# A graph-attention and transformer layer on one core: masks of the additive scores moved from TensorE to VectorE, with a new order of the work around them

## What was changed

The masks of both additive scores are no longer added by a TensorE product. VectorE adds them in the instruction that also takes the negated maximum (`tensor_tensor_reduce`, eight of 128x128 in stage A and two in stage B), which replaces its maximum over a whole half; it stores the negated scores, so the exponentials get `scale=-1.0`. On TensorE `v` moves from behind the first qk transposes to between the two head products, ahead of the additive transposes `p_t`; `h_t` moves from bank `b7` to `b6`, and in `b6` `v` now comes ahead of `p_t_1`. ScalarE takes the additive exponentials behind the qk ones, copies `v` behind `wh_0`, and forms `gat2_gp` high at the start of the next iteration. VectorE is ordered accordingly: both qk maxima first, then the low parts, `y2`, and the additive maxima; the additive normalisation comes behind the first qk one.

```diff
--- before.py
+++ after.py
@@ -68,10 +68,10 @@
     ("proj", "b7", "E", "y2_ready"), ("qk_scores_0", "d0", "C", "qk_exp_0"), ("qk_scores_1", "d1", "C", "qk_exp_1"),
-    ("ffn1", "b4", "D", "hid_high"), ("wh2_0", "b5", "B", "wh2_ready_0"), ("h_t", "b7", "D", "h_t_ready"),
+    ("ffn1", "b4", "D", "hid_high"), ("wh2_0", "b5", "B", "wh2_ready_0"), ("h_t", "b6", "D", "h_t_ready"),
     ("ffn2", "b4", "D", "y_ready"), ("wh2_1", "b7", "B", "wh2_ready_1"), ("wh_0", "d0", "A", "wh_ready_0"),
-    ("wh_1", "d1", "A", "wh_ready_1"), ("p_t_0", "b5", "A", "p_t_ready_0"), ("p_t_1", "b6", "A", "p_t_ready_1"),
-    ("qk_probs_t_0", "d0", "C", "qk_pt_ready_0"), ("v", "b6", "C", "v_ready"),
+    ("wh_1", "d1", "A", "wh_ready_1"), ("p_t_0", "b5", "A", "p_t_ready_0"), 
+    ("qk_probs_t_0", "d0", "C", "qk_pt_ready_0"), ("v", "b6", "C", "v_ready"), ("p_t_1", "b6", "A", "p_t_ready_1"),
     ("f2_t", "b4", "B", "f2_t_ready"), ("gat_0", "d1", "A", "gat_ready_0"),
@@ -204,7 +204,7 @@
         qk_pt = sb("qk_pt", [P, RT, OB, G, P])
-        gap = sb("gap", [P, 2])
+        gap = sb("gap", [P, 5])
         qk_sum = sb("qk_sum", [P, RT, OB * G])
@@ -411,10 +411,9 @@
                         by_graph = ps[:].rearrange("p (h b m) -> p b h m", h=2, b=G)
-                        pe.matmul(ps[:], ident_b[:], mask4[:].rearrange("p a n -> p (a n)"), start=True, stop=True)
                         for b in range(G):
                             pe.matmul(by_graph[:, b], f_t[:, b, :], pick_r[:, 2 * hp:2 * hp + 2, :],
-                                      start=False, stop=False, skip_group_check=True)
+                                      start=(b == 0), stop=False, skip_group_check=True)
                         for h in range(2):
@@ -535,6 +534,13 @@
                     wh_product(0)
+                if C:
+                    pe.wait_ge(*read("v", it))
+                    ps = at("v")
+                    for b in range(G):
+                        mm = split_product(ps[:, b * F:(b + 1) * F], chunks(x1_t, lambda t, k: t[:, k, b, :]),
+                                           chunks(wv_w, lambda t, k: t[:, k, :]))
+                    mm.then_inc(pe_done["v_done"], 1)
                 if it.first(1):
@@ -565,13 +571,6 @@
                     qk_probs_transposed(0)
-
...
                 if B:
@@ -607,10 +606,8 @@
                     pe.wait_ge(dve_done["f2_t_ready"], n_b)
-                    pe.matmul(ps[:, 0:G * P], ident_b[:], mask4[:, 0:G, :].rearrange("p a n -> p (a n)"),
-                              start=True, stop=True)
                     pe.matmul(ps[:, 0:G * P], pick2_r[:, 1, :], f2_t[:].rearrange("p b n -> p (b n)"),
-                              start=False, stop=True, skip_group_check=True).then_inc(pe_done["add2_scores_done"], 1)
+                              start=True, stop=True).then_inc(pe_done["add2_scores_done"], 1)
                 if C:
@@ -690,11 +687,18 @@
                     act.wait_ge(prepared["b1_ready"], 1)
-                if A:
-                    for hp in range(HA // 2):
-                        act.wait_ge(pe_done[f"add_scores_done_{hp}"], n_a)
-                        act.activation(flat(add_p[:, 2 * hp:2 * hp + 2], "h b m"), at(f"add_scores_{hp}")[:], ACT.Copy,
-                                       scale=SLOPE).then_inc(act_done[f"slope_{hp}"], 1)
+                def slope(hp):
+                    act.wait_ge(pe_done[f"add_scores_done_{hp}"], n_a)
+                    act.activation(flat(add_p[:, 2 * hp:2 * hp + 2], "h b m"), at(f"add_scores_{hp}")[:], ACT.Copy,
+                                   scale=SLOPE).then_inc(act_done[f"slope_{hp}"], 1)
+
+                if A:
+                    slope(0)
+                if D:
+                    act.wait_ge(dve_done["gat2_ready"], n_d)
+                    act.activation(gat2_gp[0][:], gat2_g, ACT.Copy).then_inc(act_done["gat2_high"], 1)
+                if A:
+                    slope(1)
                 if O:
@@ -710,11 +714,20 @@
                         t = add_p[:, j // G, j % G, :]
-                        a = act.activation(t, t, ACT.Exp, bias=add_max[:, j:j + 1], accum_out=add_sum[:, j:j + 1])
+                        a = act.activation(t, t, ACT.Exp, bias=add_max[:, j:j + 1], scale=-1.0,
+                                           accum_out=add_sum[:, j:j + 1])
                     a.then_inc(act_done[f"add_exp_{hp}"], 1)
 
-                if A:
-                    add_exp(0)
+                def qk_exp(half):
+                    act.wait_ge(dve_done[f"qk_max_{half}"], n_c)
+                    mx = flat(qk_max[:, 2 * half:2 * half + 2], "r j")
+                    sums = flat(qk_sum[:, 2 * half:2 * half + 2], "r j")
+                    for j in range(2 * OB * G):
+                        r, ob, b = 2 * half + j // (OB * G), j // G % OB, j % G
+                        a = act.activation(qk_p[:, r, ob, b, :], at(f"qk_scores_{half}")[:, j * P:(j + 1) * P], ACT.Exp,
+                                           bias=mx[:, j:j + 1], scale=-1.0, accum_out=sums[:, j:j + 1])
+                    a.then_inc(act_done[f"qk_exp_{half}"], 1)
+
                 if D:
@@ -725,26 +738,17 @@
                     a.then_inc(act_done["hid_high"], 1)
-                if A:
-                    add_exp(1)
+                if C:
+                    qk_exp(0)
                 if D:
...
                         .then_inc(act_done["h_t_ready"], 1)
-
-                def qk_exp(half):
...
-                if C:
-                    qk_exp(0)
+                if C:
                     qk_exp(1)
+                if A:
+                    add_exp(0)
+                    add_exp(1)
 
@@ -763,6 +767,11 @@
                     wh_copy(0)
+                if C:
+                    act.wait_ge(pe_done["v_done"], n_c)
+                    act.activation(v_s[:].rearrange("p b h d -> p (b h d)"), at("v")[:], ACT.Copy)\
+                        .then_inc(act_done["v_ready"], 1)
+                if A:
                     for hp in range(HA // 2):
@@ -792,10 +801,6 @@
                     wh_w_high(0)
-                if C:
-                    act.wait_ge(pe_done["v_done"], n_c)
-                    act.activation(v_s[:].rearrange("p b h d -> p (b h d)"), at("v")[:], ACT.Copy)\
-                        .then_inc(act_done["v_ready"], 1)
                 if D:
@@ -823,7 +828,7 @@
                     for b in range(G):
-                        a = act.activation(add2_p[:, b], add2_p[:, b], ACT.Exp, bias=add2_max[:, b:b + 1],
+                        a = act.activation(add2_p[:, b], add2_p[:, b], ACT.Exp, bias=add2_max[:, b:b + 1], scale=-1.0,
                                            accum_out=add2_sum[:, b:b + 1])
@@ -858,9 +863,6 @@
                                    bias=-1.0).then_inc(act_done["gat2_exp"], 1)
-                if B:
-                    act.wait_ge(dve_done["gat2_ready"], n_b)
-                    act.activation(gat2_gp[0][:], gat2_g, ACT.Copy).then_inc(act_done["gat2_high"], 1)
 
@@ -972,16 +974,30 @@
                     dve.wait_ge(prepared["idents_ready"], 2)
-                if A:
-                    for hp in range(HA // 2):
-                        dve.wait_ge(act_done[f"slope_{hp}"], n_a)
-                        p2 = flat(add_p[:, 2 * hp:2 * hp + 2], "h b m")
-                        dve.tensor_tensor(p2, at(f"add_scores_{hp}")[:], p2, ALU.max)\
-                            .then_inc(dve_done[f"leaky_{hp}"], 1)
-                        dve.wait_ge(dve_done[f"leaky_{hp}"], n_a)
-                        dve.tensor_reduce(add_max[:, hp * HA // 2 * G:(hp + 1) * HA // 2 * G],
-                                          add_p[:, 2 * hp:2 * hp + 2].rearrange("p h b m -> p (h b) m"), AX, ALU.max,
-                                          negate=True).then_inc(dve_done[f"add_max_{hp}"], 1)
+
+                def leaky(hp):
+                    dve.wait_ge(act_done[f"slope_{hp}"], n_a)
+                    p2 = flat(add_p[:, 2 * hp:2 * hp + 2], "h b m")
+                    dve.tensor_tensor(p2, at(f"add_scores_{hp}")[:], p2, ALU.max)\
+                        .then_inc(dve_done[f"leaky_{hp}"], 1)
+
+                def add_minus_max(hp):
+                    dve.wait_ge(dve_done[f"leaky_{hp}"], n_a)
+                    dve.memset(gap[:, 2 + hp:3 + hp], 0.0)
+                    for j in range(hp * HA // 2 * G, (hp + 1) * HA // 2 * G):
+                        p = add_p[:, j // G, j % G, :]
+                        d = dve.tensor_tensor_reduce(out=p, in0=p, in1=mask4[:, 0, :], scale=-1.0, scalar=3e38, op0=ALU.add,
+                                                     op1=ALU.min, accum_out=add_max[:, j:j + 1])
+                    d.then_inc(dve_done[f"add_max_{hp}"], 1)
+
+                if A:
+                    leaky(0)
+                if D:
+                    dve.wait_ge(act_done["gat2_high"], n_d)
+                    dve.tensor_tensor(flat(gat2_gp[1][:], "k b n"), flat(gat2_g, "k b n"),
```

(97 more changed lines are left out.)

## The computation

```python
def gat_heads(x, adj, W, a):                    # W: [H, 256, 256]
    Wh = einsum('bnf,hfo->bhno', x, W)
    e = (Wh @ a[:, :O])[:, :, :, None] + (Wh @ a[:, O:])[:, :, None, :]     # "additive" scores
    e = where(e > 0, e, 0.01 * e)
    attn = softmax(where(adj > 0, e, -1e9))
    return einsum('bhnm,bhmo->bhno', attn, Wh)
h = elu(gat_heads(x, adj, W_heads, a_heads))    # 4 heads, concatenated to 1024
g = elu(gat_heads(h, adj, W_out, a_out))        # one head ("additive 2")
y = layernorm(relu(g @ w1 + b1) @ w2 + b2 + g) * gamma + beta
x1 = layernorm(x + y)
q, k, v = x1 @ Wq.T + bq, x1 @ Wk.T + bk, x1 @ Wv.T + bv       # 8 heads of 32
p = softmax(where(adj == 0, -inf, q @ k.T / sqrt(32)))         # "qk" scores
out = layernorm(x1 + (p @ v) @ Wo.T + bo)
```

## The kernel as it stood

| | |
|---|---|
| time, median of 3 | 1139.37 us (1137.47 to 1139.64) |
| profiled execution | 1137.51 us, span 1135.7 us |
| TensorE (PE) busy | 1095.1 us, 96% |
| VectorE (DVE) busy | 909.3 us, 80% |
| ScalarE (ACT) busy | 887.3 us, 78% |
| GpSimd (POOL) busy | 384.3 us, 34% |
| chain that ended last | PE 93%, DVE 3%, ACT 1%, issue 1% |
| granted TensorE clock | 0.988 of full |

### Profiler output for the unedited kernel

How to read it: one execution, slowest core, us unless ns; L and a number is a source line. 1 busy time by engine, 2 the same in 40 slices (tenths; PEclk the granted TensorE clock), 3 DMA queues, 4 the chain that set the end, 5 groups by cost and what they waited for, 6 DMA issues and landing times.

```text
span 1135.7 us, 27187 instructions
## 1 busy us (share of the span) xinstructions
PE 1095.1 (96%) x9686; PEld 1019.2 (90%) x9718; DVE 909.3 (80%) x2738; ACT 887.3 (78%) x2734; POOL 384.3 (34%) x496
## 2 busy tenths in 40 slices
PE   9889999999999999999999999999999999999874
PEld 8779999999999999999999999999999999999763
DVE  4668888888888888888888888888888888888754
ACT  5557887788888778788877878887787888788654
POOL 1333233342323343333334333333433233342421
PEclk8999999999999999999999999999999999999988
DMA  8000010000000000000000000000000000000000
GB/s 280 20 20 14 17 30 29 2 29 29 28 28 28 28 0 28 28 28 28 28 27 1 28 28 28 28 28 16 12 28 28 28 28 28 9 9 20 10 11 29
DMA packets 27875, 32.35 MB, mean 28 GB/s; under 512 B 2694, under 2 KB 23434, under 8 KB 27578
## 3 DMA queue, kind: packets, MB, share of 16 engines
q1 hardware_dynamic: 27184, 31.47, 8.7%
q10 hardware_dynamic: 650, 0.34, 0.1%
HBM read 23.41 MB, written 8.39 MB: 28 GB/s over the span
## 4 chain that ended last, share of the span: by engine, by line
PE 93%; DVE 3%; ACT 1%; issue 1%; DMA 0%; POOL 0%; ACTq 0%; POOLq 0%; DVEq 0%
PE b L392 40%; PE d L392 16%; PE d L589 10%; PE d L563 5%; PE d L448 3%; PE b L670 3%; PE b L649 3%; PE b L548 2%; PE b L416 2%; PE b L623 1%; PE b L604 1%; PE b L419 1%; PE b L502 1%; PE b L414 1%; PE b L659 1%
## 5 line engine op out<-in xcount | busy, mean ns | idle before, releaser
L741 ACT ACTIVATE qk_p<-d,qk_max 128x128 f32<-128x128 f32 x512 | 178.9, 411 | 2.5 <-DVE qk_max L1004 2.5
L907 POOL TENSOR_TENSOR h_res<-h_res,b_r 128x256 f32<-128x256 f32 x64 | 47.1, 756 | 304.2 <-ACT h_res L732 304.2
L884 POOL TENSOR_TENSOR vare<-mv,eps 128x2 f32<-128x2 f32 x96 | 62.1, 647 | 250.6 <-DVE mv L967 250.6
L392 PE MATMUL b<-wo_w_high,gat_gp_high 128*128 128x258 f32 x512 | 145.0, 283 | 1.7 <-issue 1.3
L392 PE MATMUL b<-wo_w_high,gat_gp_low 128*128 128x258 f32 x512 | 144.6, 282 | 0.0
L392 PE MATMUL b<-wo_w_low,gat_gp_high 128*128 128x258 f32 x512 | 144.2, 282 | 0.0
L751 ACT ACTIVATE wh<-d 128x1024 f32<-128x1024 f32 x64 | 65.6, 1025 | 91.6 <-PE d L392 91.6
L1004 DVE CUSTOM_DVE_ANT_0 d<-d,mask 128x128 f32<-128x128 f32 x512 | 130.1, 325 | 2.0 <-issue 2.0
L932 POOL TENSOR_TENSOR gat_gp_low<-gat_g,gat_gp_high 128x1024 fp32r<-128x1024 f32 x32 | 76.2, 2381 | 161.7 <-ACT gat_gp_high L831 161.7
L589 PE MATMUL d<-add_pt,wh 128*128 128x128 f32 x1024 | 128.0, 278 | 2.0 <-ACT wh L751 2.0
L741 ACT ACTIVATION_READ_ACCUMULATOR qk_p<-d,qk_max 128x1 f32 x512 | 129.4, 253 | 0.0
(11 more groups left out here) (186 smaller groups left out, 3565.4 us busy)
## 6 DMA issues: line engine op xcount, KB each, us to landing
x_in<-in_xT SPq DMA_DIRECT2D x32, 256.0 KB, 2.9
x_res<-in_x SPq DMA_DIRECT2D x32, 256.0 KB, 2.9
out_x<-out_s SPq DMA_DIRECT2D x32, 256.0 KB, 2.2
gat_g<-in_W_headsT SPq DMA_DIRECT2D x1, 1024.0 KB, 5.3
wh<-in_W_heads SPq DMA_DIRECT2D x2, 512.0 KB, 9.0
qk_p<-in_W_outT SPq DMA_DIRECT2D x1, 1024.0 KB, 10.9
shared<-in_W_out SPq DMA_DIRECT2D x1, 1024.0 KB, 13.3
qk_pt<-in_w SPq DMA_DIRECT2D x2, 256.0 KB, 9.0
```

The source lines that it names most:

```text
L392: mm = pe.matmul(dst, lhs[a][k], rhs[b][k], start=(k == 0 and i == 0), stop=(k == n - 1 and i == 2))
L741: a = act.activation(qk_p[:, r, ob, b, :], at(f"qk_scores_{half}")[:, j * P:(j + 1) * P], ACT.Exp, bias=mx[:, j:j + 1], scale=-1.0, accum_ ...
L884: pool.tensor_tensor(vare[:], var, eps[:], ALU.add).then_inc(vare_ready, 1)
L907: p = pool.tensor_tensor(h_res[:, b], h_res[:, b], b2_r[:], ALU.add)
```

## Timing with the edit

Slower: a run takes 3.1% more time than it did.

The changed kernel takes 1174.58 us (median of four runs, 1173.23 to 1174.70) against 1139.39 us before: ratio 1.0308, 95% interval 1.0293 to 1.0323. It is 35.2 us slower, where 4 us were forecast.

What follows compares the result with a forecast made beforehand. TensorE, 96% busy, was taken to bound the kernel. New waits of 0.65 us a group (21 us) against a removal near 0.5 us (16 us) left about 4 us more: 1143 us, range 1130 to 1153.

Steps and rivals of the forecast that it cites:

- First step: Whole kernel: TensorE, 96% busy, bounds it; only work taken off it and new waits in its stream count.
- Second step: Mask products on TensorE: removing two whole and one half gains 0.33 to 0.62 us a group, likelier near 0.5.
- Third step: TensorE ahead of the first aggregation: without v to cover the second head product's bank copy, it waits about 0.25 us.
- Fourth step: Second additive transposes: v's copy in their bank costs 0.4 us a group; a late additive normalisation overlaps with it.
- a late normalisation: Additive softmax, ending last on ScalarE: normalisation as late as v's copy, overlapping; on a fuller ScalarE, 1153 us.
- both waits: TensorE, from v's move: 0.25 us before the first aggregation, 0.4 us at the second additive transposes; 0.65 us a group.

## Review

### Why the prediction was wrong

The prediction was 1143 us, with 1130 to 1153 as its range; 1174.6 us were measured. The direction was right, the size not.

**The main cause.** TensorE now waits for the additive normalisation, VectorE's last step of the additive softmax, which the transposes p_t read. It has to be ready when v, the product for the values, is through; it comes 0.82 us later, and with v's and the transposes' starts TensorE takes 3.23 us from v to the end of p_t, where the same products need 2.20 us (v 1.41 us where nothing waits behind it, the transposes 0.79). That is 1.03 us in each of 28 groups, about 29 us, an estimate. Two more waits, 0.43 us for the copy of the second head product and 0.20 us for y2, stand against 0.60 us gained up to ffn2, the second product of the feed-forward part, and 0.10 us by v's new place; by these distances a group is 0.96 us longer, and 0.99 us was measured. Two things hold the normalisation up, one behind the other:

- VectorE comes to it late. Two of its eight mask-and-maximum instructions a group take 0.82 and 0.81 us in place of 0.28, under GpSimd's addition of a bias; and the qk normalisation stands ahead of it. With GpSimd's addition left out the kernel took 1157.6 us, 17.0 us less; with the additive normalisation put first, 1161.3 us. Each took 0.5 us off a group. The two were not tried together.
- ScalarE ends the additive exponentials late, as they now stand behind the qk ones. In both of these runs VectorE waited for the last of them, 0.47 and 0.76 us. When the normalisation was put first and the exponentials were shortened as well, TensorE waited for v's copy in their place, and the kernel took 1157.3 us.

So the late normalisation alone accounts for some 17 us. With it out of the way v's copy holds the same transposes for 0.48 us a group, the two waits named above stay, and the kernel is still 16.7 us above the 1140.6 us of the kernel before beside it.

**First step: only TensorE's stream counts, since it is 96% busy and 93% of the chain, and VectorE only 80% busy. This failed.** In the kernel before, VectorE worked without a gap from gat2 low (the low parts of the second graph-attention result) to behind the qk normalisation. In that row stand y2, whose bank TensorE's transposes h_t take, and hid low, which ffn2 reads:

```profile
595.57 0.68 DVE L1014 TENSOR_TENSOR shared<-b,x1b 128x512 f32<-128x512 f32 x1
596.17 0.68 DVE L1018 TENSOR_TENSOR hid_p_low<-hid,hid_p_high 128x512 fp32r<-128x512 f32 x1
596.50 0.60 PE L502 MATMUL b<-ident,shared 128*128 128x128 f32 x4
597.00 0.36 PE L392 MATMUL b<-w_w_high,hid_p_high 128*128 128x256 f32 x1
```

ffn2 starts 0.15 us behind the end of hid low, no later than where it is seen to wait for it (631.88 and 632.03 us with the masks left out), and h_t 0.25 us behind the end of y2. So TensorE met the row at both with almost nothing to spare. The busy share averages that row with VectorE's idle time at other places. The row cannot be seen in the waits, as overlapping matmul records cover a wait of a tenth of a microsecond. The runs show it: the same masks on VectorE in the old order, with nothing else moved, gave 1157.2 us, 18.8 us above the 1138.4 us of the kernel before beside it, with h_t waiting for y2 in 29 groups; VectorE's row and the group both grew by 0.52 us. The prediction counted VectorE's added work as free.

**Second step: the removal is worth 0.33 to 0.62 us a group, likelier 0.5. As work it was sized right, as time it was not.** One mask took 0.23 us of issue, two of them 0.45 us. The third gave nothing: from x1_t to q, the stretch it stood in, it is 2.11 us with and without it, as q starts 0.15 us after VectorE's low part, which follows ScalarE's copy. But with all masks left out of TensorE and put nowhere, the old kernel took 1140.8 us against 1138.4: no gain at all. In the change 0.60 us did come up to ffn2, because h_t and hid low no longer stand behind y2; its price is told next. With h_t in the other bank and hid low ahead of y2 the kernel before took 1136.9 us with the masks on TensorE and 1136.9 us without them, against 1139.7 us beside them.

**Not in the prediction: a wait for y2 behind ffn2.** With y2 last in that row, the second output product waits for its bank:

```profile
615.35 0.68 DVE L1039 TENSOR_TENSOR shared<-b,x1b 128x512 f32<-128x512 f32 x1
616.08 0.39 PE L392 MATMUL b<-wo_w_high,gat_gp_high 128*128 128x258 f32 x1
```

VectorE ends y2 at 616.03 us and the product starts at 616.08. The stretch from ffn2 to the first head product is 0.20 us a group longer; that y2 is the reason is read from these times and was not tried by itself.

**Third step: TensorE waits about 0.25 us for the second head's copy, as v no longer covers it. Right in kind, and too small.** The stretch from the qk transposes to the first aggregation took 1.37 us, against 0.79 and 0.22 without v in between, so 0.36 us, and 0.07 us more in the aggregation behind it.

**Fourth step: v's copy delays p_t_1, the second half of these transposes, by 0.4 us, and a late normalisation overlaps with it. The copy was sized right, the overlap was not, and this is the largest term that was missed.** The copy's wait is real: with the normalisation first and the exponentials shortened TensorE waited for it in 29 groups, and v to the end of p_t took 2.68 us, 0.48 over the bare 2.20. But the normalisation was later than the copy, and set 1.03 us where 0.4 was counted. The waits that the prediction summed to 0.65 us a group came to 1.46 us. The prediction named it, priced it at 10 us in all as its upper end, 1153 us, and summed nothing for it: ScalarE's row of hid, sixteen qk and eight additive exponentials, and VectorE's behind it, could be added up from the timelines. That two mask instructions would be held up by GpSimd stood nowhere in it.

**v's place blamed.** The prediction charged both waits to v. With v alone put back the kernel took 1231.3 us, 56.7 us more: given a late normalisation, v stands where TensorE would idle. About half of these 56.7 us is the clock. It fell to 0.50 after the longer wait in 18 of 28 groups, and such a group is some 1.57 us longer than one where it did not, 28 us, an estimate.

### What to carry to other kernels

A busy share of 96% on one engine does not make the others free: measure the distance between starts in the engine's order, and look in the same stretch for a second engine that works without a gap. Before moving work off the busiest engine, leave it out and put it nowhere. Here that gained nothing in the old order (1140.8 against 1138.4 us), nor with h_t in the other bank and hid low ahead of y2 (1136.9 us with the masks and without). When work moves to VectorE, look at what GpSimd does at that time, and sum the row of every engine that ends in front of the waiting product.

### What the runs showed of the hardware

A VectorE instruction with both inputs in SBUF and a GpSimd addition hold one another up. Mask-and-maximum on `add_p` (SBUF) took 0.28 us alone and 0.82 us under an addition of GpSimd. The same kind of instruction on the qk scores has one input in PSUM, and in the kernel before it ran under the same addition of GpSimd without loss: none of the 186 that overlapped with it took more than 0.34 us, as elsewhere.

```profile
597.81 1.47 POOL L907 TENSOR_TENSOR h_res<-h_res,b_r 128x256 f32<-128x256 f32 x2 [9.58 <-ACT h_res L732]
598.13 0.33 DVE L1004 CUSTOM_DVE_ANT_0 d<-d,mask 128x128 f32<-128x128 f32 x1
```

The other way round, in the kernel before, a GpSimd addition of 128x2 that started at 602.42 us took 1.12 us, under VectorE's normalisation from 602.26 to 603.49. Where neither a normalisation of VectorE nor one of its low parts lay beside it, it took 0.20 us in either kernel:

```profile
602.42 1.12 POOL L884 TENSOR_TENSOR vare<-mv,eps 128x2 f32<-128x2 f32 x1 [3.15 <-DVE mv L967]
```

The Trainium skill, "SBUF — State Buffer", section "Who interferes with whom", says that an instruction of VectorE with two SBUF inputs contends with one of GpSimd that reads SBUF, that the ports they share are an exclusive lock, and that the order of issue decides who blocks. The trace agrees: 1.12 us on the GpSimd side, where VectorE had started first, and 0.54 us more on each of two instructions of VectorE, where GpSimd had. The effect on the time is shown by the run without GpSimd's addition, 17.0 us less.

A wait of 0.82 us left TensorE's granted clock at 1.00 through the whole middle of the changed kernel. With v put back the wait was 2.20 us. In 18 of 28 groups the clock then fell to 0.50, in the group shown some 1.4 us after the work had gone on, and a product of twelve matmuls took 4.43 us in place of 2.89; in the ten others the same wait left it at 1.00. What decides between the two, the runs do not show.
